# A graph layer's finishing pass on five row tiles, its halved sum made on GpSimd and its aggregated means and variances in PSUM

### What does this kernel compute?

```python
edge_attn_exp = exp(edge_attn - max(edge_attn))            # 8 heads
attn_sum = segment_sum(edge_attn_exp.T, dst)
attn_norm = edge_attn_exp / (attn_sum[dst].T + 1e-10)
out = segment_sum(attn_norm[..., None] * h[:, src], dst)   # N x 256, 8 heads of 32
gat = out + x
x1 = layernorm(x + gat)                                    # eps 1e-5, over the 256 features
# then: two rounds of h = segment_sum(w * t[src], dst), with matmuls, biases and leaky relus
x2 = layernorm(x1 + second_layer(x1))
```

### Which lines change?

The two buffers become five (`res1`, `small`), and the pass runs over a list of batches in straight code instead of a loop. x is loaded into the result tile itself. TensorE reads `sums` and `heads` directly, and a product with a small constant matrix (`den_mix`, 2 on the diagonal and 2e-10 in the guard's row) gives twice the guarded denominator; ScalarE's copies are gone. VectorE takes one reciprocal and writes half the attention to SBUF (`att1`); GpSimd adds it to x. The rows are half of what they were, so the norm has EPS / 4. Means and variances go to PSUM (`mv_p`, banks 6 and 7). The norm of batch b comes after the division of batch b + 1, the shift after that of b + 2. The third round's norm keeps its means and variances in SBUF.

```diff
@@ -193,6 +193,17 @@
         pair_of_batches(TURNS - 1, stages)
 
     T0, T1 = 2, 4
+    ROWS1 = 5
+    FINISH = [Batch(b, b % ROWS1, b // ROWS1, b * T1 * P, T1, P) for b in range(FULL_TILES // T1)]
+    for t in range(FULL_TILES // T1 * T1, FULL_TILES + 1):
+        b = len(FINISH)
+        FINISH.append(Batch(b, b % ROWS1, b // ROWS1, t * P, 1, P if t < FULL_TILES else LAST_NODES))
+    assert len(FINISH) >= 2 * ROWS1
+
+    def stored(sems, eng):
+
+        for s in range(ROWS1):
+            eng.wait_ge(sems[s], 16 * len(range(s, len(FINISH), ROWS1)))
 
     def nodes(table, bt):
...
@@ -305,10 +319,9 @@
         due = hot[1][0:1, 0:2 * TURNS - LAG]
 
         take = carve(work)
-        sums_tile = [take(T1 * D).rearrange("p (k n) -> p k n", k=KB) for s in (0, 1)]
-        x_res = [take(T1 * D).rearrange("p (t f) -> p t f", t=T1) for s in (0, 1)]
-        res1 = [take(T1 * D).rearrange("p (t f) -> p t f", t=T1) for s in (0, 1)]
-        heads_tile = [hot[s][:, 0:T1 * P] for s in (0, 1)]
+        att1 = [take(T1 * D).rearrange("p (t f) -> p t f", t=T1) for s in (0, 1)]
+        res1 = [take(T1 * D).rearrange("p (t f) -> p t f", t=T1) for s in range(ROWS1 - 1)]
+        res1.append(hots[:, 0:T1 * D].rearrange("p (t f) -> p t f", t=T1))
 
         take = carve(heads)
...
-        guard_c = [small[s][:, 0:T1] for s in (0, 1)]
-        rcp_c = [small[s][:, 8:8 + T1 * H] for s in (0, 1)]
-        stats_c = [small[s][:, 40:40 + T1 * 6].rearrange("p (t a) -> p t a", t=T1) for s in (0, 1)]
-        mv_c = [small[s][:, 64:64 + T1 * 2].rearrange("p (t a) -> p t a", t=T1) for s in (0, 1)]
-        dev_c = [small[s][:, 72:72 + T1] for s in (0, 1)]
-        rstd_c = [small[s][:, 80:80 + T1] for s in (0, 1)]
-        shift_c = [small[s][:, 88:88 + T1] for s in (0, 1)]
+        rcp_c = [small[s][:, 8:8 + T1 * H] for s in range(ROWS1)]
+        stats_c = [small[s][:, 40:40 + T1 * 6].rearrange("p (t a) -> p t a", t=T1) for s in range(ROWS1)]
+        mv_c = [small[s][:, 64:64 + T1 * 2].rearrange("p (t a) -> p t a", t=T1) for s in range(ROWS1)]
+        mv_p = [banks[6 + s][:, 0:T1 * 2].rearrange("p (t a) -> p t a", t=T1) for s in (0, 1)]
+        dev_c = [small[s][:, 72:72 + T1] for s in range(ROWS1)]
+        rstd_c = [small[s][:, 80:80 + T1] for s in range(ROWS1)]
+        shift_c = [small[s][:, 88:88 + T1] for s in range(ROWS1)]
...
@@ -463,12 +477,11 @@
 
             sp.wait_ge(R[0]["added"], GROUPS)
 
-            def load_res(bt):
-                at_least(sp, p1_y, bt.b - 1)
-                sp.dma_start(x_res[bt.slot][0:bt.rows, 0:bt.tiles, :], nodes(x, bt)).then_inc(p1_x[bt.slot], 16)
-            over_batches(sp, T1, load_res)
-
-            sp.wait_ge(p1_copied, 2 * batches(T1))
+            for bt in FINISH:
+                at_least(sp, p1_out[bt.slot], 16 * bt.turn)
+                sp.dma_start(res1[bt.slot][0:bt.rows, 0:bt.tiles, :], nodes(x, bt)).then_inc(p1_x[bt.slot], 16)
+
...
             pool.memset(neg_max[1][:, :], -LOWEST).then_inc(consts_ok, 1)
             pool.memset(run_max[1][:, :], LOWEST).then_inc(consts_ok, 1)
             pool.memset(idx_cols[:, CPAD:CPAD + BLOCK], 0).then_inc(consts_ok, 1)
+            pool.memset(den_mix[:, :], 0.0).then_inc(mix_step, 1)
+            pool.wait_ge(mix_step, 1)
+            pool.affine_select(out=den_mix[0:H, :], in_=den_mix[0:H, :], compare_op=ALU.not_equal, fill=2.0, base=0,
+                               pattern=[[-1, H]], channel_multiplier=1).then_inc(mix_ok, 1)
+            pool.memset(den_mix[REC:REC + 1, :], 2e-10).then_inc(mix_ok, 1)
+            pool.wait_ge(mix_ok, 2)
+            pool.memset(eps4_col[:, :], EPS / 4).then_inc(mix_ok, 1)
             pool.memset(heads[:, :], 0.0).then_inc(heads_zero, 1)
 
             pool.wait_ge(cols_done, 3 * ROWT)
...
@@ -560,8 +579,14 @@
             for s in (0, 1):
                 pool.wait_ge(p0_out[s], 32 * (batches(T0) // 2))
             by_windows(pool, gather(0), plain_gather0)
-            for s in (0, 1):
-                pool.wait_ge(p1_out[s], 16 * (batches(T1) // 2))
+
+            for bt in FINISH:
+                n, s, t = bt.rows, bt.slot, bt.tiles
+                y = res1[s][0:n, 0:t, :]
+                pool.wait_ge(p1_x[s], 16 * (bt.turn + 1))
+                pool.wait_ge(p1_att, bt.b + 1)
+                pool.tensor_tensor(y, y, att1[bt.b % 2][0:n, 0:t, :], ALU.add).then_inc(p1_y, 1)
+            stored(p1_out, pool)
             by_windows(pool, gather(1), plain_gather(2, 1))
             for s in (0, 1):
                 pool.wait_ge(p2_out[s], 16 * TURNS)
...
@@ -696,32 +721,21 @@
             last = TAIL[-1].slot
             act.activation(pos_max[:, :], neg_max[last][:, :], ACT.Copy, scale=-1.0).then_inc(pos_ready, 1)
             act.wait_ge(pos_ready, 1)
-            EARLY = 4 * T1 * P
+            EARLY = 2 * T1 * P
 
             def guard(n0, n1):
 
                 row = heads[REC:REC + 1, n0:n1]
                 act.activation(row, row, ACT.Exp, bias=pos_max[REC:REC + 1, 0:1]).then_inc(pos_ready, 1)
             guard(0, EARLY)
-            act.wait_ge(pos_ready, 2)
-
-            def copy_tile(bt):
-                at_least(act, p1_turned, bt.b - 1)
-                act.sem_inc(waited, 1)
-                n = (bt.tiles - 1) * P + bt.rows
-                act.activation(sums_tile[bt.slot][:, :, 0:n], sums3[:, :, bass.ds(bt.n0, n)], ACT.Copy).then_inc(p1_copied, 1)
-                act.activation(heads_tile[bt.slot][0:REC + 1, 0:n], heads[0:REC + 1, bass.ds(bt.n0, n)], ACT.Copy).then_inc(p1_copied, 1)
-                if isinstance(bt.b, int) and bt.b == 3:
-
-                    guard(EARLY, N)
-                    act.wait_ge(pos_ready, 3)
-
-            def root_var(var_ready, done):
+            guard(EARLY, N)
+
+            def root_var(var_ready, done, eps, mv):
 
                 def step(bt):
                     s, n, t = bt.slot, bt.rows, bt.tiles
                     act.wait_ge(var_ready, bt.b + 1)
-                    act.activation(dev_c[s][0:n, 0:t], mv_c[s][0:n, 0:t, 1], ACT.Sqrt, bias=eps_col[0:n, 0:1]).then_inc(done, 1)
+                    act.activation(dev_c[s][0:n, 0:t], mv(bt)[0:n, 0:t, 1], ACT.Sqrt, bias=eps[0:n, 0:1]).then_inc(done, 1)
                 return step
 
             def scale_rows(res, shift_ready, done):
@@ -740,12 +754,15 @@
                     act.wait_ge(row_ready, bt.b + 1)
                     act.dma_start(nodes(table, bt), res[bt.slot][0:bt.rows, 0:bt.tiles, :]).then_inc(out_sem[bt.slot], 16)
                 return step
-            norm1 = (root_var(p1_var, p1_dev), scale_rows(res1, p1_shift, p1_row), store(p1_row, table2, res1, p1_out))
-
-            def finish_rows(bt):
+            norm1 = (scale_rows(res1, p1_shift, p1_row), store(p1_row, table2, res1, p1_out))
+            root_var1 = root_var(p1_var, p1_dev, eps4_col, lambda bt: mv_p[bt.b % 2])
+            act.wait_ge(mix_ok, 3)
+            root_var1(FINISH[0])
+            for bt in FINISH:
+                if bt.b + 1 < len(FINISH):
+                    root_var1(FINISH[bt.b + 1])
                 for step in norm1:
                     step(bt)
-            over_batches_ahead(act, T1, copy_tile, finish_rows)
 
             act.activation(iota_p, iota_f[:, :], ACT.Copy).then_inc(iota_ok, 1)
             act.wait_ge(weights_in, 16 * 9)
...
@@ -970,17 +987,21 @@
             by_windows(pe, attend_windows, attend_plain)
 
 
-            def turn_sums(bt):
-                pe.wait_ge(p1_copied, 2 * bt.b + 2)
-                at_least(pe, p1_y, bt.b - 1)
-                n, s = bt.rows, bt.slot
+            pe.wait_ge(R[0]["added"], GROUPS)
+            pe.wait_ge(mix_ok, 3)
+            for bt in FINISH:
+                n, s = bt.rows, bt.b % 2
+                at_least(pe, p1_att, bt.b - 1)
                 for t in range(bt.tiles):
+                    at = bt.n0 + t * P
                     for k in range(KB):
-                        pe.transpose(wide[s][0:n, t * D + k * P:t * D + (k + 1) * P], sums_tile[s][:, k, t * P:t * P + n], ident[:, :])
-                    mm = pe.transpose(banks[4 + s][0:n, t * (REC + 1):(t + 1) * (REC + 1)], heads_tile[s][0:REC + 1, t * P:t * P + n],
-                                      ident[0:REC + 1, 0:REC + 1])
+                        pe.transpose(wide[s][0:n, t * D + k * P:t * D + (k + 1) * P], sums3[:, k, at:at + n], ident[:, :])
+                pe.wait_ge(pos_ready, 2 if bt.b < 2 else 3)
+                for t in range(bt.tiles):
+                    at = bt.n0 + t * P
+                    mm = pe.matmul(banks[4 + s][0:n, t * H:(t + 1) * H], heads[0:REC + 1, at:at + n], den_mix[:, :],
+                                   start=True, stop=True)
                 mm.then_inc(p1_turned, 1)
-            over_batches(pe, T1, turn_sums)
 
 
             pe.wait_ge(weights_in, 16 * 9)
...
@@ -1311,7 +1332,7 @@
                 plain_add(1, 0)()
             by_windows(dve, attend_windows, attend_plain)
 
```

(103 more changed lines are left out.)

### What does the profiler show before the change?

How to read it: one execution, slowest core, us unless ns; L and a number is a source line. 1 busy time by engine, 2 the same in 40 slices (tenths; PEclk the granted TensorE clock), 3 DMA queues, 4 the chain that set the end, 5 groups by cost and what they waited for, 6 DMA issues and landing times.

```text
span 6717.0 us, 95802 instructions
## 1 busy us (share of the span) xinstructions
PE 4523.7 (67%) x19770; PEld 2630.3 (39%) x19770; DVE 2938.3 (44%) x8885; ACT 1421.6 (21%) x3844; POOL 4757.5 (71%) x5001
## 2 busy tenths in 40 slices
PE   7567777767777646776777777776666666666665
PEld 5344444444444323444444444443333333333333
DVE  4555555555555474333333333334444444444444
ACT  1233333333333351111111111111111111111111
POOL 0677777777777507777777777776777777777776
PEclk9788888888888757888888887887777777777777
DMA  5344444444444353333333333333444444444443
GB/s 164 95 109 109 109 109 108 109 108 109 108 109 108 84 169 109 111 111 111 111 111 111 111 111 111 111 111 93 117 117 117 117 117 117 117 117 118 117 117 98
DMA packets 391354, 758.36 MB, mean 113 GB/s; under 512 B 137655, under 2 KB 231672, under 8 KB 391318
## 3 DMA queue, kind: packets, MB, share of 16 engines
q0 software_dynamic: 239136, 659.92, 35.0%
q10 hardware_dynamic: 70462, 52.75, 2.5%
q1 hardware_dynamic: 81720, 45.29, 2.4%
HBM read 704.52 MB, written 53.05 MB: 113 GB/s over the span
## 4 chain that ended last, share of the span: by engine, by line
PE 30%; POOL 28%; issue 21%; DMA 10%; DVE 8%; DVEq 2%; ACT 1%; ACTq 1%; POOLq 0%; SPq 0%
POOL work L537 28%; PE wide L883 24%; DMA work<-table,idx 9%; DVE hot L1399 2%; PE wide L1012 2%; DVEq L1163 1%; PE wide L895 1%; PE wide L857 1%; DMA table_dst<-work 1%; DMA table<-work 1%; PE wide L918 1%; DVE sums L1454 1%; DVE turned_top L1220 0%; DVE score L1210 0%; DVE leaky L1212 0%
## 5 line engine op out<-in xcount | busy, mean ns | idle before, releaser
L537 POOL DMA_INDIRECT work<-table,idx x4983 | 4724.2, 948 | 1767.8 <-issue 1654.3
L883 PE MATMUL wide<-work,hot 128*64 128x256 f32 (+1 forms) x9966 | 3205.8, 485 | 1177.0 <-DMA work<-table,idx 749.0
L883 PEld LDWEIGHTS wide<-work,hot 128*64 128x64 f32 x9966 | 1652.3, 175 | 2408.6 <-issue 1670.2
L1412 DVE TENSOR_TENSOR sums<-sums,wide 128x128 f32 x832 | 240.2, 289 | 1909.2 <-PE wide L895 1723.2
L618 ACT ACTIVATE group_sums<-wide 64x256 f32<-64x256 f32 (+1 forms) x1248 | 471.4, 378 | 2561.3 <-PE wide L883 2558.8
L1399 DVE TENSOR_SCALAR hot<-wide,rel_cols,heads 128x64 f32<-128x64 f32 x3322 | 862.7, 335 | 107.1 <-DVE sums L1412 103.9
L895 PE MATMUL wide<-ident,group_sums 64*128 64x64 f32 x2496 | 409.6, 244 | 199.1 <-ACT group_sums L618 175.1
L1233 DVE TENSOR_TENSOR work<-work,wide 128x1024 f32<-128x1024 f32 x416 | 481.3, 1212 | 2.4 <-ACT wide L646 2.4
L895 PEld LDWEIGHTS wide<-ident,group_sums 64*128 64x128 f32 x2496 | 247.4, 138 | 530.5 <-issue 503.0
L595 ACT ACTIVATE idx<-idx_cols 128x12 int32 (+1 forms) x420 | 86.5, 207 | 1335.5 <-DMA work<-table,idx 1314.7
L1012 PE MATMUL wide<-heads 128*91 128x256 f32 x1104 | 308.0, 402 | 8.7 <-DVE heads L1419 8.6
(11 more groups left out here) (128 smaller groups left out, 2751.0 us busy)
## 6 DMA issues: line engine op xcount, KB each, us to landing
work<-table,idx POOLq DMA_INDIRECT x4983
table<-work ACTq DMA_DIRECT2D x48, 264.0 KB, 2.4
heads<-table SPq DMA_DIRECT2D x137, 91.0 KB
table<-heads ACTq DMA_DIRECT2D x137, 91.0 KB
out<-heads ACTq DMA_DIRECT2D x137, 91.0 KB
work<-in_x SPq DMA_DIRECT2D x48, 256.0 KB, 2.7
work<-in_x SPq DMA_DIRECT2D x24, 512.0 KB, 3.5
table<-work ACTq DMA_DIRECT2D x24, 512.0 KB, 4.0
```

The costliest lines, as they stand in the source:

```text
L537: pool.indirect_dma_start(gathered(blk.slot, widths[r])[0:blk.rows, c, :], None, tables[r], bass.IndirectOffsetOnAxis(ap=idx[blk.slot][0:b ...
L883: mm = pe.matmul(banks[2 + half][0:WINDOW, 0:widths[r]], hot[blk.slot][0:rows, c * WINDOW:(c + 1) * WINDOW], gathered(blk.slot, widths[r]) ...
L1412: dve.tensor_tensor(win, win, new, ALU.add).then_inc(R[r]["added"], 1)
```

### How fast was the old version?

| what | value |
|---|---|
| median of 3 runs | 6712.1 us (6711.31 to 6719.94) |
| the profiled execution: its time, its span | 6719.56 us, 6717.0 us |
| busy share of the span: TensorE, VectorE, ScalarE, GpSimd | 67%, 44%, 21%, 71% |
| the pass, by the chain: from the first exponential of the guard row (L704) to the end of the last store | 2324.45 us to 2496.79 us |
| first guard piece 2.0 us, second (L704, 10452 elements) | 9.0 us; the chain shows 8.79 us of "issue" from 2337.14 |
| VectorE, mean of one: L1347, L1349, L1352 | 0.145, 0.187, 0.353 us |
| VectorE: four L1323 end to end, L1331, L1333 | 0.38, 0.17, 0.16 us |
| ScalarE: four L733 end to end, L724; issue of a store | 2.07, 0.30; 0.38 us |
| TensorE: one tile of a batch (two L979 and one L980), start to start, with the granted clock at 0.50 | 0.86 us |
| load and store of 512 KB, issue to landing (stage before the first round) | 3.5 us, 4.0 us |
| VectorE's clearing of `sums` after the pass (L1454) | 20.9 us, from 2512.64 us |

### What was predicted before the run?

VectorE was taken to pace the pass between rounds one and two: from about 2337 us, 22 batches at 4.2 us (92 us) plus about 13 us end it near 2442 us, 55 us sooner, giving 6659 us, range 6645 to 6680.

### What happened to the run time?

Run time went down by 0.84%.

The changed kernel takes 6659.0 us (median of 4 runs, 6657.35 to 6661.88); the kernel before, on the same chip, takes 6716.0 us (6711.31 to 6720.15). The ratio is 0.9916, with a 95% interval of 0.9899 to 0.9933, so the change gains 57.0 us, give or take some 11 us.

A forecast was written before the change was run, and what follows sets the result against it.

The forecast's parts named there:

- VectorE sets the pace, and less work on it is a shorter batch: Pass between rounds one and two: about 1.65 us of VectorE's 5.3 us work per batch goes, leaving 3.7 us.
- The wait for the store falls away with five buffers: Same pass: the rest of the 5.95 us batch beyond 5.3 us of work is a store wait that should mostly go.
- The other engines fit: Same pass, per batch: TensorE needs 3.5 us and ScalarE, without its copies, about 3.3 us, so both fit.
- A batch of 4.2 us: Same pass: VectorE's 3.7 us raised to 4.2 us for 1 MB moved per batch and more waits across engines.
- The start: Start of the pass: the second guard exponential, about 9.9 us, holds batch 2 and the first root until about 2337 us.
- The end: After the 22 full batches: last norm, scaling, stores and two small batches take about 13 us, ending near 2442 us.
- GpSimd fits: Same pass: GpSimd's addition of 1024 elements takes at most some 2.3 us, scaled from a select of 128 elements.
- GpSimd and VectorE hold each other up on SBUF: Rival in the pass: a batch takes 7 us, the kernel 6722 to 6726 us; chance of slower 0.02.
- straight code that is fetched too slowly: Alternative cause in the pass for a 7 us batch and a 6722 to 6726 us kernel; chance of slower 0.02.

### Why was the prediction right?

The forecast was 6659 us with a range of 6645 to 6680, and 6659.0 us was measured. The main cause: the finishing pass between the first and the second round became 57.1 us shorter, from 172.3 to 115.2 us. Its 22 full batches from the third on took 3.93 us each instead of 5.96, which is 44.6 us, and they began 15.1 us earlier in the pass. Nothing behind the pass took that back, because GpSimd starts the next gathers only when the pass's last store has landed. Behind the start of the clearing of the sums the two traces differ by 1 us.

**VectorE sets the pace, and less work on it is a shorter batch: right, but a second path was as long.** The prediction took 1.65 us off VectorE's 5.3 us per batch and got 3.7 us; the trace has 3.71 us. Putting the one addition (1.22 us) back on VectorE alone made a batch 4.98 us and lost 21.7 us of the 57.0 us. But in the kernel before, the chain of waits does not stay on VectorE. In nearly every pair of batches it leaves VectorE for the scaling and the store, and comes back to the addition that needs the freed buffer. Between two such additions, at 2402.34 and 2414.23 us, stand:

```profile
2407.77 2.08 ACT work L733 x4
2410.01 4.03 DMA table<-work
```

**The wait for the store falls away with five buffers: right in kind, but mis-sized, and more was hanging on it than the prediction weighed.** It put some 0.6 us per batch down to this wait. In the 22 batches of the kernel before, VectorE waited for stores 3.7 us in all, 0.17 us a batch; 4.0 us more were waits for square roots. What the buffers are worth doesn't show in these waits: with four buffers instead of five and VectorE's work unchanged, a batch took 4.97 us and 23.5 us of the gain were lost. The trip of a buffer (store 4.8 to 6.0 us, load 3.5 to 4.7, addition 2.36, statistics, scaling) takes 15.8 to 16.2 us for four batches with five buffers, 4.00 us each, and so is the tighter limit of the changed kernel for 16 of its batches. Either undone alone, the work or the fifth buffer, holds the batch near 5.0 us, so to get below that both were needed. No run made only one of the two on the kernel before.

**The other engines fit: right, with less room than forecast on TensorE.** TensorE was put at 3.5 us a batch (four tiles at 0.86 us, which is 3.44). It takes 3.71 us, as much as VectorE. ScalarE was put at 3.3 us, more than its rows before add up to (2.07 + 0.30 + 0.38 = 2.75 us); it takes 2.7 us (2.06 + 0.26 + 0.38).

**A batch of 4.2 us: a little too high.** The margin of 0.5 us over VectorE's work, for transfers at a higher rate and more waits between engines, was twice too large: the average is 3.93 us. With only a quarter of each later load of x the batch was 3.74 us and the pass 4.2 us shorter, so nearly all of the margin that was needed is the transfers, by way of the buffer's trip. Over 22 batches the term came out as 86.5 us instead of 92.

**The start: right.** The second guard exponential (9.84 us, 9.9 forecast) holds back batch 2, whose division starts 13.3 us into the pass where 12.5 was forecast, against 28.4 us before. Those 15.1 us are the second largest part of the gain. In the kernel before, ScalarE came to that exponential (9.01 us) only at 2336.91 us, behind copies of four batches, and the first square root came behind it, for which VectorE waited 8.54 us:

```profile
2347.56 0.18 DVE L1331 RECIPROCAL small<-small 128x4 f32<-128x4 f32 x1 [8.54 <-ACT small L724]
```

No run undid this part by itself: it is read from the two traces.

**The end: too short.** 13 us were forecast for what follows the 22 batches, and 15.4 us were measured. The norm of a batch now comes one batch after its division and the shift one later, and the last store lands after 5.6 us, with the loads of the weights issued just ahead of it; before it took 1.7 us. This miss (2.4 us) and that of the start (0.8 us) went against the 6 us of the batches: 115.2 us against some 118 forecast.

**The total to 0.1 us: luck.** The forecast was 53.1 us below the 6712.1 us known then, and the gain was 57.0 us. That miss of 3.9 us was made up by the kernel before, whose median beside the changed kernel was 6716.0 us, 3.9 us higher. The four runs of the changed kernel alone spread over 4.5 us.

**GpSimd fits: right, the size just missed.** The bound was 2.3 us for 1024 elements, worked out from a select of 128; the addition takes 2.35 us. The same addition on VectorE takes 1.22 us, so GpSimd is 1.92 times slower. By the Trainium skill, GPSIMD Engine Reference, section 3.1, GpSimd's addition of two tensors is 1.96 times slower than VectorE's, at 2048 elements; this case's trace agrees.

**GpSimd and VectorE hold each other up on SBUF, the strongest way to the other side: the mechanism is real and small here.** Means and variances in PSUM leave the shift with one SBUF input. With them back in SBUF the shift waited for every addition that was running, up to 1.2 us, and took 0.403 us on average instead of 0.162. The kernel still gained 55.2 us of 57.0. The Trainium skill, SBUF - State Buffer, section "Who interferes with whom", says that a VectorE instruction with two SBUF inputs contends with a GpSimd instruction that reads SBUF; the trace agrees, with shifts that end within 0.03 us of the addition. So PSUM is worth 1.5 us in one profile of each kernel (132.3 against 130.8 us from the first guard exponential to the clearing), which is less than the spread of the runs. The other half of this danger, straight code that is fetched too slowly, doesn't show: the batches run at VectorE's 3.71 us where no buffer is waited for.

### What carries over to other kernels?

- In a stage with several limits close together, work out each: the work per batch of the busiest engines, and the trip of one buffer divided by the batches that it leads on. Here they were 3.71 us (VectorE and TensorE) and 4.00 us, and the batch took 3.93 us. Either one addition more on VectorE or one buffer less, and nothing else, made the batch 5.0 us.
- A short wait for a buffer can hide a long path: VectorE waited only 0.17 us a batch for stores before, yet one buffer less in the changed kernel cost 1.04 us a batch.
- Work moved to a slower engine need not cost time as long as that engine's time per batch, here 2.35 us, lies under the pace; but it lengthens the trip of a buffer, here by 2.36 of some 16 us, so count the buffers anew.
- When a small operation waits for another engine, look at what comes next: if that needs the same engine's result, most of the wait was due anyway. Here 5.8 us of such waits made the pass 1.5 us longer.

### What did the runs show of the hardware?

- A VectorE operation on 128x4 elements with both inputs in SBUF took up to 1.21 us when a GpSimd addition was running, and 0.16 us when none was or when one input lay in PSUM. It ended within 0.03 us of the addition, so it waited for the whole of what was left of it. An addition that began after the shift did not stretch it.
- TensorE's granted clock was 0.50 (1.2 GHz) all through the pass, in both kernels. In the changed kernel it was 0.78 on average from 2310 to 2320 us, where the engine was busy for 6.2 of 10 us, and 0.50 from 2320 us to the end of the pass. It stayed at 0.50 although TensorE then executed for 20 of 20 us. At this clock its 3.71 us a batch equal VectorE's, and the buffer's trip takes 4.00, so, by these figures, still less work on VectorE would gain nearly nothing; no run tried it.
- From issue to landing, 512 KB loads took 4.6 us and stores 4.8 us (medians of the 16 loads and 20 stores on `work`) where the core moved 257 to 273 GB/s, against 3.5 and 4.0 us in the kernel before at 157 to 183 GB/s.
